# A recurrent vision tower on eight cores: four engines' orders written out from one plan

### Which function is being tuned?

```python
def _L0_tok_ref(x, W1, b1, W2, b2):            # x: 16 x 1 x 1024 x 256
    h = tanh(x @ W1 + b1)
    energy = transpose(h @ W2 + b2, (0, 3, 2, 1))
    weights = softmax(squeeze(energy, -1), axis=1)   # axis of length 1
    return (x * weights[..., None]).sum(axis=1)

def _L0_attn_ref(x, W_k, W_v, W_q):            # 16 steps, 1024 lanes, 32 blocks of 8 x 8
    k, v, q = x @ W_k.T, x @ W_v.T, x @ W_q.T
    def step(S, kvq):
        k_norm = k_t / (norm(k_t) + 1e-06)
        retrieved = einsum('bnij,bnj->bni', S, k_norm)
        delta = v_t - retrieved
        S_new = tanh(S + einsum('bni,bnj->bnij', delta, k_norm))
        Sq = einsum('bnij,bnj->bni', S_new, q_t)
        return S_new, Sq * silu(Sq)
    return scan(step, zeros, (k, v, q))[1]

def _L0_ffn_ref(x, W1, b1, W2, b2):            # 8 groups, 256 -> 1024 -> 256
    h1 = einsum('gmh,goh->gmo', xg, W1) + b1
    return einsum('gmo,gho->gmh', h1, W2) + b2

h = _L0_tok_ref(x, ...)
h = h + _L0_attn_ref(_layernorm(h), ...)
h = h + _L0_ffn_ref(_layernorm(h), ...)
return h
```

### Which lines change?

The loops over turns are gone. The calls of GpSimd, TensorE, ScalarE and VectorE are written out one by one in a fixed order, so that a call may stand anywhere, and a fold can be cut into pieces that stand between the matmuls of the scan. What else changes:

- Inputs arrive in chunks of 2, 2, 4, 4 and 4 steps; later loads wait for the first ones to land, and groups of fold weights are loaded between the later chunks.
- The first batch of row statistics covers 2 steps instead of 4.
- The query product and its sum are one instruction for both halves, apart from step 15. On GpSimd it stands behind both state-by-key products of the following step or later, where before the half products stood between them.
- Unit keys, the powers of the second layer norm, its transposes, the products with the folded weights, the additions and the stores are done for two steps at once, apart from steps 14 and 15.
- Folding is one unit ahead in the last steps: 13 is folded before the last `rec_b` of step 15, and 14 and 15 after it. All units use `fold_b`.
- At step 0 the outer product is written straight to the state.

```diff
-    return HALVES * step + half + 1
+CHUNKS = [(0, 2), (2, 4), (4, 8), (8, 12), (12, 16)]
+BATCHES = [(0, 2), (2, 8), (8, 16)]
+KEYS = [(0, 1), (1, 2), (2, 4), (4, 6), (6, 8), (8, 10), (10, 12), (12, 14), (14, 16)]
+RAW_BEFORE = [0, 2, 3]
+
+
+def part_of(parts, step):
+    return next(i for i, (lo, hi) in enumerate(parts) if lo <= step < hi)
...
         @block.sync
         def _(sp):
             def load_columns(c):
-                lo, hi = c * CHUNK, (c + 1) * CHUNK
+                lo, hi = CHUNKS[c]
                 sp.dma_start(xt[:, :, lo * P:hi * P], x_cols[:, :, lo * P:hi * P]).then_inc(xt_in[c], 16)
 
...
+            def load_weights(c, w):
+                sp.dma_start(rows[c][:], w).then_inc(rows_in[c], 16)
+
             def load_group(g):
+                if g >= RING:
+                    sp.wait_ge(part_b_ready, KT * (g - RING + 1))
                 sp.dma_start(w1g[:, g % RING], ffn_w1[g]).then_inc(group_in[g % RING], 16)
                 sp.dma_start(w2g[:, g % RING], ffn_w2[g]).then_inc(group_in[g % RING], 16)
 
-            sp.dma_start(rows["k"][:], w_k).then_inc(rows_in["k"], 16)
+            def store_pair(p):
+                sp.wait_ge(y_done, p + 1)
+                sp.dma_start(out[2 * p:2 * p + 2].rearrange("s l d -> l s d"), h2[:, 2 * p:2 * p + 2]).then_inc(stored, 16)
+
+            def store_late(m):
+                sp.wait_ge(late_done, m - LATE + 1)
+                sp.dma_start(out[m], h2[:, m]).then_inc(stored, 16)
+
+            load_weights("k", w_k)
             load_columns(0)
-            sp.dma_start(rows["v"][:], w_v).then_inc(rows_in["v"], 16)
             load_rows(0)
+            load_weights("v", w_v)
+            sp.wait_ge(rows_in["k"], 16)
+            load_weights("q", w_q)
             load_columns(1)
-            sp.dma_start(rows["q"][:], w_q).then_inc(rows_in["q"], 16)
             load_rows(1)
-            for c in range(2, CHUNKS):
-                load_rows(c)
-                load_columns(c)
+            sp.wait_ge(x_in[0], 16)
+            load_columns(2)
+            load_rows(2)
             sp.dma_start(b2g[:], ffn_b2).then_inc(b2_in, 16)
-            for g in range(RING):
-                load_group(g)
-            for turn in range(STEPS + 6):
-                m = turn - 6
-                u = fold_in(turn - 1)
-
-                if u is not None and u % KT == KT - 1 and u // KT + RING < GROUPS:
-                    sp.wait_ge(part_b_ready, u + 1)
-                    load_group(u // KT + RING)
-                if has(m):
-                    sp.wait_ge(y_done, m + 1)
-                    sp.dma_start(out[m], h2[:, m]).then_inc(stored, 16)
-            sp.wait_ge(stored, 16 * STEPS)
-
+            load_group(0)
+            load_columns(3)
+            load_rows(3)
+            load_group(1)
+            load_columns(4)
+            load_rows(4)
+            load_group(2)
+            load_group(3)
+            load_group(4)
+            load_group(5)
+            store_pair(0)
+            load_group(6)
+            store_pair(1)
+            load_group(7)
+            store_pair(2)
+            store_pair(3)
+            store_pair(4)
+            store_pair(5)
+            store_pair(6)
+            store_late(14)
+            store_late(15)
+            sp.wait_ge(stored, 16 * (LATE // 2 + 2))
...
+            def query_product(n, halves):
                 gp.wait_ge(qry_taken, n + 1)
+                for h in halves:
+                    gp.wait_ge(state_new[h], n + 1)
                 if n > 0:
-                    gp.wait_ge(read_ready, two(n - 1, h))
-                tt(out_prod[:, h].rearrange("p (n i j) -> p j n i", i=BLK, j=BLK),
-                   state[:, n % 2, h].rearrange("p (j n i) -> p j n i", j=BLK, i=BLK),
-                   qry[:, n % 2, h * HKEY:(h + 1) * HKEY].rearrange("p (j n) -> p j n", j=BLK).unsqueeze(3)
-                   .broadcast_to([P, BLK, HBLOCKS, BLK]),
-                   ALU.mult).then_inc(outp_done, 1)
...
-            def layer_norm2(m):
-                gp.wait_ge(ve2_ok, m + 1)
-                tt(rstd2[:, m:m + 1], ve2[:, m:m + 1], mhalf[:], ALU.pow).then_inc(rstd2_ok, 1)
-
-            unit_key(1)
-            for n in range(STEPS):
-                if has(n - 1):
-                    query_product(n - 1, 1)
-                if n in WEIGHT_TURNS:
-                    weights(WEIGHT_TURNS[n])
-                if n in GAIN_TURNS:
-                    gains(GAIN_TURNS[n])
-                if has(n + 1):
-                    retrieve(n + 1, 0)
-                if n > 0 and n in EXP_TURNS:
-                    exponential(EXP_TURNS[n])
-                if has(n):
-                    query_product(n, 0)
-                for m in DEVIATIONS.get(n, []):
-                    layer_norm2(m)
-                if n not in (0, 2) and has(n + 2):
-                    unit_key(n + 2)
-                if has(n + 1):
-                    retrieve(n + 1, 1)
-                if n in (0, 2):
-                    unit_key(n + 2)
-                if n == 0:
-                    exponential(EXP_TURNS[n])
-
-            def late_norm(m):
+                    gp.wait_ge(read_ready, n)
+                lo, hi = halves[0], halves[-1] + 1
+                tt(out_prod[:, lo:hi].rearrange("p h (n i j) -> p h j n i", i=BLK, j=BLK),
+                   state[:, n % 2, lo:hi].rearrange("p h (j n i) -> p h j n i", j=BLK, i=BLK),
+                   qry[:, n % 2, lo * HKEY:hi * HKEY].rearrange("p (h j n) -> p h j n", h=hi - lo, j=BLK).unsqueeze(4)
+                   .broadcast_to([P, hi - lo, BLK, HBLOCKS, BLK]), ALU.mult).then_inc(outp_done, 1)
+
+            def inverse_deviations(p):
+                c = slice(2 * p, 2 * p + 2)
+                gp.wait_ge(ve2_ok, p + 1)
+                tt(rstd2[:, c], ve2[:, c], mhalf[:], ALU.pow).then_inc(rstd2_ok, 1)
...
+
+            unit_keys(1)
+            retrieve(1, 0)
+            retrieve(1, 1)
+            weights(1)
+            weight_squares(1)
+            variances(1)
+            gains(1)
+            query_product(0, [0, 1])
+            unit_keys(2)
+            retrieve(2, 0)
+            gain_squares(1)
+            retrieve(2, 1)
+            query_product(1, [0, 1])
+            retrieve(3, 0)
+            unit_keys(3)
+            unit_keys(4)
+            retrieve(3, 1)
...
+            retrieve(9, 0)
+            retrieve(9, 1)
+            query_product(8, [0, 1])
+            retrieve(10, 0)
+            inverse_deviations(2)
+            retrieve(10, 1)
+            query_product(9, [0, 1])
+            retrieve(11, 0)
+            unit_keys(7)
...
+            retrieve(15, 0)
+            retrieve(15, 1)
+            query_product(14, [0, 1])
+            query_product(15, [0])
+            inverse_deviations(6)
+            query_product(15, [1])
+            late_variance(14)
+            late_deviation(14)
+            late_variance(15)
+            late_deviation(15)
...
+            def turn_normals(p):
+                pe.wait_ge(xn2_ready, 2 * p + 2)
+                for i in range(2):
+                    for k in range(KT):
+                        last = tr(mix_b[:, i * DIM + k * P:i * DIM + (k + 1) * P], xn2[:, i, k * P:(k + 1) * P],
+                                  start=(i == 0 and k == 0), stop=True)
+                last.then_inc(xn2tr_ready, 1)
+
+            def feed_forward(p):
+                pe.wait_ge(xn2T_ready, p + 1)
+                pe.wait_ge(wc_ready, KT * (p + 1))
+                for i in range(2):
+                    for k in range(KT):
+                        last = mm(mix_b[:, i * DIM:(i + 1) * DIM], xn2T[:, p % 2, i, k * P:(k + 1) * P],
+                                  wc[:, p % WC_RING, k, :], start=(k == 0), stop=(k == KT - 1), skip_group_check=True)
+                last.then_inc(y_ready, 1)
...
             def fold(u, lo, hi):
-
                 g, h = divmod(u, KT)
                 if lo == 0:
                     pe.wait_ge(group_in[g % RING], 16 * GROUP_DMAS * (g // RING + 1))
-                    if u >= TAIL_UNIT:
-                        pe.wait_ge(outer_done, two(STEPS - 1, u - TAIL_UNIT))
-                    elif u > 0:
-                        pe.wait_ge(wc_ready, u)
-                    else:
-                        pe.wait_ge(e_ready, 2)
                 for o in range(lo, hi):
-                    last = mm(unit_bank(u)[:, 0:DIM + 1], w2g[:, g % RING, o, h * P:(h + 1) * P], w1g[:, g % RING, o, :],
+                    last = mm(fold_b[:, 0:DIM + 1], w2g[:, g % RING, o, h * P:(h + 1) * P], w1g[:, g % RING, o, :],
                               start=(o == 0), stop=(o == OT - 1), skip_group_check=True)
                 if hi == OT:
                     last.then_inc(part_b_ready, 1)
...
-            for n in range(STEPS):
-                before = fold_in(n - 1)
-                if 0 < n < STEPS:
-                    retrieved(n, 1)
-                    value(n, 1)
-                    delta(n, 1)
```

(237 more changed lines are left out.)

1325 lines of the change are left out of this document (874 added, 451 removed).

### Where does the old version spend its time?

One profiled execution on the slowest core, in us unless ns is written; L12 is line 12 of the kernel. 1 busy time (PEld: TensorE's weight loads), 2 busy tenths in 40 slices (PEclk: granted clock), 3 DMA queues, 4 the chain that ended last, 5 costly groups with the idle time before them and its releaser, 6 DMA issues.

```text
span 218.1 us, 3184 instructions; the slowest of 8 cores (210.2 to 218.1 us)
## 1 busy us (share of the span) xinstructions
PE 184.1 (84%) x994; PEld 149.7 (69%) x994; DVE 161.0 (74%) x240; ACT 133.7 (61%) x332; POOL 147.5 (68%) x122
## 2 busy tenths in 40 slices
PE   6379797699889796698988989898989898989974
PEld 6238484687678575587776767777777777778852
DVE  2056996964959959296969796979797786969823
ACT  2108746265654688676768667675757585769830
POOL 2000369873568969396979797979797988967500
PEclk9859999659999999889999999999999999999999
DMA  6999999400000370007301820290047000000012
GB/s 123 242 255 367 299 306 313 188 9 0 3 0 0 90 299 0 0 0 280 131 0 20 333 86 3 51 362 20 5 140 293 0 24 24 5 24 6 25 48 72
DMA packets 7015, 24.24 MB, mean 111 GB/s; under 512 B 852, under 2 KB 3030, under 8 KB 4950
## 3 DMA queue, kind: packets, MB, share of 16 engines
q1 hardware_dynamic: 6848, 23.90, 33.1%
q10 hardware_dynamic: 150, 0.13, 0.4%
HBM read 21.93 MB, written 2.10 MB: 110 GB/s over the span
## 4 chain that ended last, share of the span: by engine, by line
PE 33%; POOL 32%; ACT 12%; issue 12%; DMA 5%; DVE 3%; POOLq 0%; SPq 0%; ACTq 0%; DVEq 0%
POOL ret_prod L345 16%; POOL out_prod L356 11%; PE fold_b L568 8%; PE rec_b L409 5%; DMA xt<-x_cols 5%; PE mix_b L460 4%; PE del L568 3%; PE mix_b L552 3%; POOL key L335 3%; ACT qry L738 2%; POOL rstd L364 2%; ACT state L729 2%; PE del L460 2%; PE fold_b L447 2%; PE del L409 1%
## 5 line engine op out<-in xcount | busy, mean ns | idle before, releaser
L345 POOL TENSOR_TENSOR ret_prod<-state,key 128x1024 f32<-128x1024 f32 x30 | 59.2, 1974 | 27.4 <-ACT state L729 27.3
L356 POOL TENSOR_TENSOR out_prod<-state,qry 128x1024 f32<-128x1024 f32 x32 | 66.8, 2088 | 4.9 <-ACT qry L738 3.9
L974 DVE SCALAR_TENSOR_TENSOR upd<-del,gain_sq,key 128x1024 f32<-128x1024 f32 x32 | 40.9, 1277 | 25.1 <-PE del L409 25.1
L568 PE MATMUL fold_b<-w1g,w2g 128*128 128x257 f32 x224 | 54.4, 386 | 0.0
L568 PEld LDWEIGHTS fold_b<-w1g,w2g 128*128 128x128 f32 x224 | 41.9, 197 | 5.1
L409 PE MATMUL rec_b<-ident,ret_prod 128*128 128x128 f32 x240 | 32.8, 281 | 8.9 <-POOL ret_prod L345 8.2
L409 PEld LDWEIGHTS rec_b<-ident,ret_prod 128*128 128x128 f32 x240 | 27.2, 144 | 17.2 <-POOL ret_prod L345 13.5
L992 DVE TENSOR_REDUCE read_sum<-out_prod 128x128 f32<-128x1024 f32 x32 | 38.6, 1208 | 0.0
L985 DVE TENSOR_TENSOR state<-state,upd 128x1024 f32<-128x1024 f32 x30 | 36.6, 1221 | 1.0
L729 ACT ACTIVATE state<-state 128x1024 f32<-128x1024 f32 x30 | 31.6, 1052 | 0.0
L335 POOL TENSOR_TENSOR key<-key,nrecip 128x256 f32<-128x256 f32 x15 | 11.0, 730 | 23.2 <-DVE nrecip L961 23.2
(11 more groups left out here) (134 smaller groups left out, 260.4 us busy)
## 6 DMA issues: line engine op xcount, KB each, us to landing
w1g<-ffn_w SPq DMA_DIRECT2D x8, 1028.0 KB, 5.1
w2g<-ffn_w SPq DMA_DIRECT2D x8, 1024.0 KB, 7.8
xt<-x_cols SPq DMA_DIRECT2D x4, 512.0 KB, 11.6
x<-x_rows SPq DMA_DIRECT2D x4, 512.0 KB, 11.3
out<-h SPq DMA_DIRECT2D x16, 128.0 KB, 2.1
wk_rows<-w_k SPq DMA_DIRECT2D x1, 256.0 KB, 2.9
wv_rows<-w_v SPq DMA_DIRECT2D x1, 256.0 KB, 10.7
wq_rows<-w_q SPq DMA_DIRECT2D x1, 256.0 KB, 12.8
```

Source lines behind the costliest of these rows:

```text
L345: tt(ret_prod[:, h].rearrange("p (c i) -> p c i", i=BLK), state[:, (n - 1) % 2, h].rearrange("p (c i) -> p c i", i=BLK), key[:, n, h * HKE ...
L356: tt(out_prod[:, h].rearrange("p (n i j) -> p j n i", i=BLK, j=BLK), state[:, n % 2, h].rearrange("p (j n i) -> p j n i", j=BLK, i=BLK), q ...
L568: last = mm(unit_bank(u)[:, 0:DIM + 1], w2g[:, g % RING, o, h * P:(h + 1) * P], w1g[:, g % RING, o, :], start=(o == 0), stop=(o == OT - 1) ...
L974: stt(upd[:].rearrange("p (j c) -> p j c", j=BLK).rearrange("p j (n i) -> p j n i", i=BLK), del_b[h][:, 0:P].rearrange("p (n i) -> p n i", ...
```

### How fast was the old version?

| | us |
|---|---|
| median of 3 runs | 218.41 |
| lowest, highest | 217.53, 226.5 |
| span of the profiled execution, slowest core | 218.1 |
| spans of the eight cores | 210.2 to 218.1 |

### What was predicted before the run?

Three stretches with different limits: the head waits for data, later turns nearly fill GpSimd and TensorE, the tail is mostly TensorE folding. Sum: 218.4 - 5 (head) - 5 (early) - 4 (later) - 3.5 (tail) = 201 us, range 193 to 212.

### Faster or slower?

Change in run time: -3.5%.

The kernel after took 210.49 us (median of 6 executions, 210.17 to 211.92). The ratio to the kernel before is 0.965, with a 95% interval of 0.960 to 0.970: faster by 3.5%. I had forecast 201 us, faster by 8%. The ratio can't be read without one more fact: in all six of these executions at least one pair of cores ran at a mean granted clock of 0.83 to 0.86, and they are set against two of the six executions of the kernel before, 217.53 and 218.41 us, while the ratios of the later runs leave out every execution with such a pair.

A forecast was written before the change was run, and what follows sets the result against it.

The forecast's parts named there:

- The head: Start, waiting for first columns: half as many land by about 7 us, step 1's retrieval skips a query product; 5 us off.
- The early turns: First scan steps, 12.8 us each: cut folds should fill TensorE's gaps better; 0.8 us for each of 6 steps, 5 us.
- half-clock stretch: Early turns: one stretch at half TensorE clock (0.51), 9.66 of 10 us busy, GpSimd idle; full level elsewhere.
- The later turns: Later scan steps, 10.3 us each: query products behind both retrievals give 9.8 us; 0.5 us for 8 steps, 4 us.
- The floor of 9.1 to 9.2 us a step: Later turns: work a step holds on each of GpSimd and TensorE, beside 1.2 us of gap.
- The tail: After the last plane sum, 24.1 us, mostly TensorE folding leftovers: one fold unit less behind the scan saves 3.5 us.
- The way to the other side: Whole scan: misplaced calls cost 0.8 us a step over 14 steps, head still gains 5 us: 225 us; slower 0.06.

### Why was the prediction wrong?

The main cause of the measured 210.5 us, a gain of only 3.5%, is TensorE's clock. At the full clock the kernel after takes 189.3 to 191.9 us against 217.5 before, 12 to 13% less. With a low pair, that is a pair of cores at 0.81 of the clock for the rest of the scan (a mean under 0.93), it takes 203 to 212 us, and the slowest core sets the time. The unchanged kernel after, run six times on one chip, took 189.3 and 191.9 us where no pair was low and 203.2, 207.0, 209.3 and 209.4 where one was; inside one execution the low pair took 207 us and the others 184 to 188 us. In the timing of the change all six executions had low pairs, and the 3.5% sets them against two executions of the kernel before at its full-clock time.

The forecast was 201 us, 17.5 us off the kernel before. The step of it that failed is that it held the full clock everywhere but in one stretch, which puts the cost of a lower clock at nothing: some 20 us were given back. The gain at the full clock was itself under-sized: it is 26 to 28 us in device time (30.7 us between the two slowest cores). Two errors of opposite sign brought the forecast nearer to the measured time than its parts were, and that is luck. So is it that the four slower executions of the kernel before in the same timing (226.5 to 229.8 us, median 228.1, clocks not on record) stand 17.6 us above the kernel after, almost exactly the gain that was forecast.

Point by point:

- **The head, 5 us forecast: right in kind.** It measured 3.4 us between the slowest cores (28.4 against 31.8 us to the second retrieval, that is state-by-key product, of step 1); the other cores got there at 24.3 to 28.3 us after the change and at 27.8 to 30.5 us before it. GpSimd's new order alone, put into the kernel before, brought it to 22.8 to 28.2 us. So the reason given, that this retrieval no longer waits behind a query product, can account for this gain; what the smaller loads add was not measured.
- **The early turns, 5 us forecast: the worst sized term.** They gave 14.7 us at the full clock between the slowest cores (62.1 against 76.8 us for six steps) and 11 us on the cores that had been fastest (62.0 against 73.0). The prediction took 0.8 us a step for better filled gaps. In fact a step went from 12.2 to 12.8 us down to 10.3 us. The waits of GpSimd for a new state fell from 27.3 to 6.9 us over the whole run, and TensorE's 15.4 us in front of the transposes of folded weights and 8.2 us in front of plane sums shrank to 0.2 and 2.1 us. The prediction also put the half-clock stretch (1.2 GHz, 0.51 in one window of 10 us) at nothing and took the level elsewhere to be full. That stretch cost about 3.7 us, the difference between the slowest core of the kernel before (76.7 us for these steps) and three cores that kept the full clock there (73.0 to 73.1). A second one, of 3.4 us from 90.7 us on, followed 4 us in which TensorE was busy for 0.74. With those waits gone, both are gone in the profile at the full clock.
- **The later turns, 4 us forecast: too small, and the stated reason was wrong.** A step went from 10.30 to 9.19 us, 7.8 us for seven steps. It was put down to GpSimd's order, with both query products behind both retrievals. That order alone, put into the kernel before, gave 217.7 us, a ratio of 1.000 (0.996 to 1.003), with a step still at 10.29 us. So the gain needs more than GpSimd's order; which of the other changes carries it was not separated. The floor of 9.1 to 9.2 us a step, read from busy times, is what the kernel reaches: GpSimd is then busy 19.09 of 20 us. What bounds it there isn't TensorE, since with a quarter of the fold products left out the kernel still took 189.6 to 190.6 us, with 9.12 us a step.
- **The tail, 3.5 us forecast: about right,** 4.8 us from the second retrieval of step 14 to the end at the full clock.
- **The step that was missing: what a TensorE without gaps does at a lower clock.** The prediction read the half-clock window of the kernel before as a dip that passes and held the full clock everywhere else. With the kernel after it fell to 0.81 at 38 to 41 us on six of eight cores and stayed until the work ran out. From 30 to 40 us TensorE had been busy for 9.51 to 10.00 us there, but so it had on the two cores that kept the full clock. There a later step takes 10.47 us with TensorE busy throughout; at the full clock it takes 9.19 us, of which TensorE's work fills an estimated 10.47 x 0.81 = 8.5. So TensorE has, by this estimate, 0.7 us a step in hand at the full clock, and is the bound at the low one. On one chip the kernel before loses 8 to 11 us with a low pair (225.5 and 228.1 against 217.5), which fits gaps (a step of 10.3 us) that take up part of it. The kernel after, which has closed them, loses 11 to 20 there (203.2 to 209.4 against 189.3 and 191.9).
- **The way to the other side, misplaced calls in a fixed order at 0.8 us a step: real, but not in this change.** Moving half of each query product between the retrievals, against a read-out that stayed where it was, cost 50 us (241.4 against 190 us), with 25.5 us of GpSimd waiting for that read-out and with TensorE's clock falling to the half level after its own waits.

What makes the clock fall to 0.81 is not settled. Two suspects were tried. The data of the folds: with zeroed folds four of six executions had a low pair, as many as of the unchanged kernel on the same chip, so nothing points to them. A merely fuller TensorE is not enough: with the query projection computed twice it was filled to 19.03 of 20 us in the kernel before, and two of four executions had no low pair. The unchanged kernel after, too, kept the full clock in two of six executions, with TensorE busy for 19.58 of 20 us in one window and 20.00 in another. That the denser kernel is hit more often is likely but not shown. On one chip the unchanged and the zeroed kernel after had a low pair in 8 of 12 executions, the kernel before in 2 of 7; over all chips it is 15 in 22 against 9 in 37, and 1 in 10 with a quarter of the fold products gone. But these counts mix chips: in the timing of the change, which gave 6 in 6, the kernel before too took 226 to 230 us in four of six executions. And a TensorE with long waits was not spared: with zeroed folds and half query products between the retrievals it waited 36.7 us for retrievals on one core, and three of five executions had pairs at 0.82 to 0.83.

The Trainium skill, page "TensorE: Matmul & The Clock Gate", section "Seeing it yourself", describes a peak-current limit that takes the clock to 13/16 (0.8125) while several cores of a die run dense matmuls, and says to budget for it in kernels on all cores. The level agrees with the 0.81 here. The page has the whole die fall; here cores 6 and 7 kept 1.000 beside cores 4 and 5 at 0.85 on the same die, and in this the measurement decides.

### What carries over to other kernels?

Before forecasting what a denser order gives, price it twice: at the full clock, and with TensorE's back-to-back work in a step divided by 0.81. If that second number is the longer step, much of the gain can come back as clock loss on the slowest core. Taken from busy time it comes out too high: the kernel before showed 9.2 us a step, which makes 9.2 / 0.81 = 11.4 us, and 10.47 us was measured. Set executions with a low clock against executions with a low clock, and full against full: here that gives about 8% and 13%, and the mixed comparison gave 3.5%. Compare by the granted clock of each pair of cores, and run the unchanged kernel on the same chip before believing that an edit has changed it. In orders written out by hand, move a producer only together with the consumer that empties its buffer.

### What was new about the hardware?

- The granted clock falls by pairs of cores. In all executions with a lasting low clock both cores of a pair (0 and 1, 2 and 3, 4 and 5, 6 and 7) had it, and their neighbours on the die often did not: 0.84 and 0.856 on cores 0 and 1 beside 0.981 and 1.0 on cores 2 and 3.
- The 0.81 level can last or pass. In the profiled execution of the kernel after it began at 38 to 41 us and held for some 160 us on all six cores that had it. In that of the kernel before, core 2 had it from about 21 to 36 us, and it was back at 1.00 by 37 us, when TensorE had fallen idle.
- The half level (0.50) followed stretches in which TensorE was mostly idle: 2.34 of 5 us and 0.74 of 4 us busy before the two later ones of the kernel before, 0.73 of 5 us in the kernel with halved query products. It cost about 3.7 us where it lasted 10 us.
- One GpSimd product over both halves costs nearly as much as two: from its start to that of the next instruction 3.84 us (129.96 to 133.80), against 3.93 us for two halves back to back in the kernel before with GpSimd's order changed (117.57 to 121.50), though each half alone is shown with 2.09 us.
